# Kept powers one by one behind the normal steps, their high halves all by ScalarE, and small transfers in smaller groups

**Trace summary.** The page is one execution under the profiler, slowest core; times in us unless marked ns, Lnnn a source line. Parts: engine busy times, 40 slices in busy tenths (PEclk is TensorE's granted clock), DMA queues, the critical chain, the costliest instruction groups (busy, mean ns, idle before and its releaser), DMA issues.

```text
span 2257.5 us, 48571 instructions
## 1 busy us (share of the span) xinstructions
PE 2120.5 (94%) x17838; PEld 1650.4 (73%) x17838; DVE 1622.7 (72%) x3479; ACT 1598.3 (71%) x2594; POOL 1285.1 (57%) x1984
## 2 busy tenths in 40 slices
PE   4799999999999999999999999999999999999989
PEld 3588887878767777777877777777787777777754
DVE  6687877778777866777767777676777667666657
ACT  5577777777767776777766777776676767767757
POOL 3244555546456665765665566666655656556546
PEclk9999999999999999999999999999999999999999
DMA  5044544443565666656366665565525555554622
GB/s 195 20 79 71 79 80 81 80 85 63 119 122 106 136 121 138 122 120 126 67 130 138 128 130 101 126 142 117 116 53 109 110 98 108 105 95 75 117 57 75
DMA packets 592492, 233.62 MB, mean 103 GB/s; under 512 B 541024, under 2 KB 547936, under 8 KB 592224
## 3 DMA queue, kind: packets, MB, share of 16 engines
q1 hardware_dynamic: 592256, 230.53, 50.8%
HBM read 71.83 MB, written 19.92 MB: 41 GB/s over the span
## 4 chain that ended last, share of the span: by engine, by line
PE 60%; ACT 9%; issue 9%; DMA 8%; SPq 6%; POOL 4%; DVE 4%; ACTq 0%; DVEq 0%; POOLq 0%
PE acc L1730 13%; PE acc L1720 12%; PE acc L1721 12%; DMA kt<-kb 7%; PE sps L1545 3%; PE tps L1525 3%; PE acc L1525 3%; PE acc L1519 3%; POOL kb L1115 3%; PE tps L1596 3%; ACT ks L1299 3%; ACT kb L1297 2%; PE acc L1596 1%; PE tps L1560 1%; PE tps L1598 1%
## 5 line engine op out<-in xcount | busy, mean ns | idle before, releaser
L1115 POOL TENSOR_TENSOR kb<-ks,kb 128x512 f16<-128x512 f32 x504 | 593.3, 1183 | 628.0 <-DVE kb L839 548.6
L844 DVE TENSOR_TENSOR pl<-sps,ph 128x512 f16<-128x512 f32 x520 | 356.7, 686 | 251.4 <-ACT sps L1288 251.1
L1287 ACT ACTIVATE ph<-sps,esc 128x512 f16<-128x512 f32 x520 | 355.4, 684 | 223.1 <-PE sps L1545 209.5
L1720 PE MATMUL acc<-hth,ph 128*128 128x257 f16 x2080 | 491.6, 276 | 0.0
L1721 PE MATMUL acc<-htl,ph 128*128 128x256 f16 x2080 | 490.8, 275 | 0.0
L1720 PE MATMUL acc<-hth,kt 128*128 128x257 f16 x2016 | 475.5, 276 | 0.0
L1721 PE MATMUL acc<-htl,kt 128*128 128x256 f16 x2016 | 475.2, 275 | 0.0
L1299 ACT ACTIVATE ks<-ks,kbias,esc 128x512 f32<-128x512 f32 x504 | 393.8, 807 | 0.0
L1288 ACT ACTIVATE sps<-sps,esc 128x512 f32<-128x512 f32 x520 | 339.8, 653 | 0.0
L1730 PE MATMUL acc<-hth,pl 128*128 128x257 f16 x2080 | 320.4, 275 | 0.0
L1730 PE MATMUL acc<-hth,kt 128*128 128x257 f16 x2016 | 312.8, 277 | 0.0
(11 more groups left out here) (254 smaller groups left out, 3633.3 us busy)
## 6 DMA issues: line engine op xcount, KB each, us to landing
rt<-turned SPq DMA_DIRECT2D x96, 256.0 KB, 4.8
xt<-x SPq DMA_DIRECT2D x36, 512.0 KB, 4.2
xb<-x SPq DMA_DIRECT2D x32, 512.0 KB, 4.8
out<-zt SPq DMA_DIRECT2D x45, 256.0 KB, 2.8
kt<-kb SPq DMA_TRANSPOSE x504, 3.1
yb<-turned SPq DMA_DIRECT2D x36, 128.0 KB, 2.7
rt<-turned SPq DMA_DIRECT2D x72, 64.0 KB, 5.2
turned<-yb SPq DMA_DIRECT2D x12, 256.0 KB, 2.4
```

What stands on the lines that cost most here:

```text
L844: V.tensor_tensor(pl[:, v % SLOTS], sps[v % 2][:], ph[:, v % SLOTS], ALU.subtract).then_inc(pl_ok, 1)
L1115: tt(kb[:, m % KB_RING, 1], ks[:, m % KS_RING], kb[:, m % KB_RING, 0], ALU.subtract).then_inc(kl_ok, 1)
L1287: A(ph[:, v % SLOTS], sps[v % 2][:], ACT.Exp, scale=esc[:]).then_inc(ph_ok, 1)
L1720: mm(bank[:, 0:C + 1], high[:, q], hth[:, c * QT + q], start=(s8 == 0 and q == 0), stop=False)
```

**Old kernel.**

- median of 3 runs: 2257.42 us (2254.16 to 2261.38)
- the profiled execution, its own time: 2259.41 us
- its span: 2257.5 us
- granted clock of TensorE, mean: 0.985
- TensorE matmuls busy: 2120.5 us (94%)
- VectorE busy: 1622.7 us (72%)
- ScalarE busy: 1598.3 us (71%)
- GpSimd busy: 1285.1 us (57%)
- 16 DMA engines, queue of SyncE: 50.8%

**Computes.**

```python
# x: (4, 256, 64, 64) float32; per image 4096 positions
# layer 0
xn = group_norm(x)                       # 32 groups
f, g, h = Wq @ xn + bq, Wk @ xn + bk, Wv @ xn + bv   # 32, 32, 256 channels
s = einsum('bki,bkj->bij', f, g)         # 4096 x 4096 per image
beta = softmax(s, axis=1)
x = x + gamma * einsum('bci,bij->bcj', h, beta)
# layer 1
y = bn_relu(w1 @ group_norm(x))          # 32 channels
packed = y[rows] * y[cols]               # all 528 pairs of channels
x = x + bn_relu(w2 @ packed + b2)
```

**Change tried.** In the kept powers all four high halves are now made by ScalarE's own exp, so VectorE's copy is never called (`kept_high` returns at once), and one kept pair of exps stands behind each normal step (the fourth in the next tile's step 0) where before two pairs stood together at step 3. GpSimd's subtractions and SyncE's transposing DMAs (`turn`) move with them. The small transfers of `spread_two` and `rotate` are split into groups that are issued at different steps. Division, row copy, a few outputs, the transposition of the result and GpSimd's products move by some steps. No matrix product is added or dropped. In the diff the comments with engine names and the helpers' one-line summaries stand for their bodies.

```diff
-HIGH_BY_ACT = (0, 2)
+HIGH_BY_ACT = (0, 1, 2, 3)
...
             # SyncE: the helpers, split (their transfers are the same)
-            def spread_two(b, c):
...
+            def spread_high(b, c, e):      # 4 transfers, after qk_hi
+            def spread_low(b, c):          # 4 transfers, after qk_lo
...
-            def rotate(n):
...
+            def y_to_dram(n):              # wait y_ok; turned <- yb
+            def rotate_first(n):           # wait ql_ok, yd_in; yb <- turned (1 or 2), rt group 4 (3)
+            def rotate_groups(n):          # rt groups 0 to 3 (4 transfers)
...
             # SyncE: the loop of the attention
-                        tile = QT * (b * NCH + J) + t // NCH + 1
+                        tile = QT * (b * NCH + J) + t // NCH
...
-                        if t % NCH in (3, 5, 6, 7) and is_kept_tile(tile):
-                            turn(tile, (3, 5, 6, 7).index(t % NCH))
+                        if t % NCH in (2, 4, 6) and is_kept_tile(tile + 1):
+                            turn(tile + 1, t % NCH // 2 - 1)
+                        if t % NCH == 1 and is_kept_tile(tile):
+                            turn(tile, KEPT - 1)
...
-                        if t == 14 and b and n % 2:
-                            rotate(n)
+                        if odd and t == 14:
+                            rotate_first(n)
+                        if odd and t == 17:
+                            rotate_groups(n)
...
-                        if t == (21 if J else 25) and b and n % 2 == 0:
-                            rotate(n)
-                        if t == 24 and nxt:
-                            spread_two(b + 1, 2 * (J - 3))
+                        if even and t == (21 if J else 25):
+                            y_to_dram(n)
+                        if even and t == (23 if J else 27):
+                            rotate_first(n)
+                        if even and t == (25 if J else 29):
+                            rotate_groups(n)
+                        if nxt and t == (23 if J % 2 else 27):
+                            spread_high(b + 1, 2 * (J - 3), 0)
+                        if nxt and t == (25 if J % 2 else 29):
+                            spread_high(b + 1, 2 * (J - 3), 1)
+                        if nxt and t == (27 if J % 2 else 31):
+                            spread_low(b + 1, 2 * (J - 3))
...
             # VectorE
-                        if s8 in (3, 6) and is_kept_tile(tile + 1):
-                            kept_high(tile + 1, 1 if s8 == 3 else 3)
+                        if s8 in (3, 7) and is_kept_tile(tile + 1):
+                            kept_high(tile + 1, s8 // 2)
...
-                        if J and t in (5, 8):
-                            finish(G - 1, (t - 5) // 3, 1)
-                        if J and t in (6, 11):
-                            second_stats(G - 1, (t - 6) // 5, 1)
+                        if J and t in (6, 8):
+                            finish(G - 1, (t - 6) // 2, 1)
+                        if J and t in (7, 11):
+                            second_stats(G - 1, (t - 7) // 4, 1)
...
             # GpSimd
-                        if t % NCH in (2, 4, 5, 7) and is_kept_tile(tile):
-                            kept_low(tile, (2, 4, 5, 7).index(t % NCH))
+                        if t % NCH == 0 and is_kept_tile(tile - 1):
+                            kept_low(tile - 1, KEPT - 1)
+                        if t % NCH in (1, 3, 5) and is_kept_tile(tile):
+                            kept_low(tile, t % NCH // 2)
...
-                        if t >= 27 and b:
+                        if b and n % 2 and t in (0, 1, 3, 4):
+                            product(n - 1, (0, 1, 3, 4).index(t) + 1)
+                        if b and n % 2 == 0 and t == 31:
+                            product(n, 0)
+                        if b and n % 2 and t >= 27:
                             product(n, t - 27)
...
             # ScalarE
-                        if s8 in (3, 5, 7) and is_kept_tile(tile + 1):
-                            for r in {3: (0, 1), 5: (2,), 7: (3,)}[s8]:
-                                kept_powers(tile + 1, r)
-                        if s8 == 5:
-                            if t > 5 or J:
-                                divide(tile - 1)
-                            if tile + 1 < TILES:
-                                row_copy(tile + 1, acc[2])
+                        if s8 == 4 and (t > 4 or J):
+                            divide(tile - 1)
+                        if s8 == 6 and tile + 1 < TILES:
+                            row_copy(tile + 1, acc[2])
+                        if s8 in (2, 4, 6) and is_kept_tile(tile + 1):
+                            kept_powers(tile + 1, s8 // 2 - 1)
+                        if s8 == 0 and (t or J) and is_kept_tile(tile):
+                            kept_powers(tile, KEPT - 1)
+                        if (J, t) == (NCH - 1, NT - 1) and b < LASTB:
+                            kept_powers(tile + 1, KEPT - 1)
...
-                        if b and J and n >= 2 and t == 2:
+                        if b and J and n >= 2 and t == 4:
                             z_out(n - 2, 1, tps[1])
...
-                        if b and 1 <= n < SHARED - 1 and t == 16:
+                        if b and 1 <= n < SHARED - 1 and t == 18:
                             z_out(n - 1, 0, tps[1])
-                        if b and J % 2 == 0 and t == (20 if J else 24):
+                        if b and J % 2 == 0 and t == (22 if J else 26):
                             y_out(n, tps[1])
-                        if nxt and t == 23:
+                        if nxt and t == 25:
                             qk_high(b + 1, 2 * (J - 3), tps[1])
...
             # TensorE
-                        if J and t in (4, 7):
-                            if t == 4 and b and n >= 1:
+                        if J and t in (5, 7):
+                            if t == 5 and b and n >= 1:
...
-                            transposed(G - 1, (t - 4) // 3, 1)
+                            transposed(G - 1, (t - 5) // 2, 1)
```

More of the change, by code:

```diff
@@ L441, in spread @@
                 sp.dma_start(gst[32:64, keys_at(c)], qkl[par][64:96]).then_inc(fg_in[par], 16)
-            def spread_two(b, c):
+            def spread_high(b, c, e):
                 sp.wait_ge(qk_hi, qk_made(b, c))
+                at, to = slice((c + e) * CH, (c + e + 1) * CH), keys_at(b * NCH + c + e)
+                q, k = slice(64 * e, 64 * e + 32), slice(64 * e + 32, 64 * e + 64)
+                sp.dma_start(fst[0:32, b % 2, at], qkh0[q]).then_inc(fg_in[0], 16)
+                sp.dma_start(fst[32:64, b % 2, at], qkh0[q]).then_inc(fg_in[0], 16)
+                sp.dma_start(gst[0:32, to], qkh0[k]).then_inc(fg_in[0], 16)
+                sp.dma_start(gst[64:96, to], qkh0[k]).then_inc(fg_in[0], 16)
+            def spread_low(b, c):
+                sp.wait_ge(qk_lo, qk_made(b, c))
                 for e in range(2):
@@ L448, in spread_two @@
                     q, k = slice(64 * e, 64 * e + 32), slice(64 * e + 32, 64 * e + 64)
[L449 to L454, removed]
                     sp.dma_start(fst[64:96, b % 2, at], qkl0[q]).then_inc(fg_in[0], 16)
                     sp.dma_start(gst[32:64, to], qkl0[k]).then_inc(fg_in[0], 16)
-            def rotate(n):
-                if n % 2 == 0:
-                    sp.wait_ge(y_ok, y_made(n))
-                    sp.dma_start(turned.rearrange("e r n -> (e r) n"), yb0[:]).then_inc(yd_in, 16)
+            def y_to_dram(n):
+                sp.wait_ge(y_ok, y_made(n))
+                sp.dma_start(turned.rearrange("e r n -> (e r) n"), yb0[:]).then_inc(yd_in, 16)
+            def rotate_first(n):
                 if n:
@@ L468, in rotate @@
                     sp.dma_start(yb0[2 * MID * i:2 * MID * (i + 1)], turned[n % 2]).then_inc(rot_in, 16)
+                for r in range(3):
+                    sp.dma_start(rt0[32 * r:32 * r + 32, 4], turned[n % 2, TURNS:TURNS + 32]).then_inc(rot_in, 16)
+            def rotate_groups(n):
                 first = n % 2 * 2 * MID * CH
@@ L472, in rotate @@
                                  bass.AP(turned, first + k * CH, [[CH, 32], [4 * CH, 4], [1, CH]])).then_inc(rot_in, 16)
-                for r in range(3):
-                    sp.dma_start(rt0[32 * r:32 * r + 32, 4], turned[n % 2, TURNS:TURNS + 32]).then_inc(rot_in, 16)
             def turn(tile, r):
@@ L513, in _ @@
                     nxt = b < LASTB and 3 <= J <= 6
+                    odd, even = b and n % 2, b and n % 2 == 0
                     for t in range(NT):
-                        tile = QT * (b * NCH + J) + t // NCH + 1
+                        tile = QT * (b * NCH + J) + t // NCH
                         if b in (1, 2) and (J, t) in PASSES:
                             pass_through(*next(passing))
-                        if t % NCH in (3, 5, 6, 7) and is_kept_tile(tile):
-                            turn(tile, (3, 5, 6, 7).index(t % NCH))
```

(16 more changed lines are left out.)

**Estimate beforehand.** The prediction took TensorE to bound the kernel while the attention runs. From 2257 us it took off 45 us of idle time won and added 5 us for new ScalarE waits: 2217 us, range 2185 to 2265 us.

**After the run.** New time over old: 0.9667, so faster.

The kernel after takes 2182.07 us (median of 4 runs, 2180.71 to 2184.41) against 2257.06 us (4 runs); the ratio is 0.9667, 95% interval 0.9649 to 0.9685. That is just under the low end of the predicted range.

A forecast was written before the change was run, and what follows sets the result against it.

The forecast's parts named there:

- TensorE's own work is left alone, so the time has to come out of its idle pieces: In the attention, TensorE is busy 484.25 of 510 us; only its idle pieces can shorten the time.
- 5 us for new waits on ScalarE: Charge for 252 more exps of 811 ns, 204 us on ScalarE, said not to bound the average: 5 us.
- A little over half of the 83.8 us is won: Of TensorE's idle time behind the kept powers, 83.8 us in four groups, 45 us is won.
- four groups of TensorE's waits: TensorE's waits: 47.4 us on ScalarE's row-of-maxima copy, 17.8 on its division, 10.2 and 8.4 on VectorE's ks and mx.
- The bursts are split: On SyncE's queue, transposes share with bursts of small transfers that also carry waits; splitting them helps, no size of its own.
- five reasons: Division before the kept exp, kept pairs spaced two steps, earlier transposes, split bursts, VectorE's copy out of the chain.
- It takes VectorE's copy out of the chain to GpSimd: In the kept powers, removes the copy for which GpSimd sat idle 548.6 us; no gain of its own given.
- the 80% forecast: ScalarE's share over the 2050 us of attention goes from 70% to about 80%, below TensorE's 95%.
- The way to a slower time that the prediction gave: In tiles with the convolution's copies, exps delay normal powers: 0.5 us in each of 96 tiles, 2285 us; slower: 15%.

**Why the prediction was wrong.**

**The main cause.** SyncE's queue sent bursts of nine or twelve small transfers between the transposing DMAs of the kept powers. At the steps at which a transposing DMA was due next, a burst held it back, by 4.7 to 8.5 us: by its issues of 0.4 to 0.6 us each, and in even chunks also by a wait inside the burst for a write to DRAM, 26.1 us in all. ScalarE waited for its buffer and TensorE for ScalarE. With the small transfers split and moved to other steps alone (and GpSimd's products moved, which the later transfers need) the kernel takes 2185.5 us against 2257.6 us, ratio 0.967; the whole change gives the same, 0.9667. Moving the products alone gives only 0.9975. Putting the bursts back into the kernel after costs 31 us, and ScalarE's wait for the transposes rises from 40.1 to 115.6 us. How the gain divides among smaller groups, other steps and the wait for DRAM was not tried one by one. The traces speak against size alone: with the transfers split, eight of them still followed each other in 9 of the 12 even chunks, and TensorE idled at most 0.6 us behind each.

**"TensorE's own work is left alone, so the time has to come out of its idle pieces": the step that failed.** The forecast of 2217 us took 45 us of TensorE's idle time as won, charged 5 us for new waits, and had no other term. That part was nearly right: the time not busy fell by 47.3 us, from 137.0 to 89.7 us, against the 40 us forecast. But the busy time fell too, by 27.6 us, a term that the forecast put at nothing: from 2120.5 to 2092.9 us, with the same 17838 matmuls, as the granted clock rose from 0.985 to 0.996. These 27.6 us and the 7.3 us of idle time are the 35 us by which the forecast was off. Before, a stall of 2.7 us was followed by two microseconds at 1.2 GHz in which TensorE started 10 matmuls, and 20 in the next two. With stalls made on purpose in 16 tiles of the kernel after, by eight more exps in each, the busy time rose by 28.0 us with no matmul added, and the time not busy by 75 us. So ending a stall gives back the stall and a piece of the lower clock behind it: 0.58 us for each microsecond of stall in the change, 0.37 us with the longer made ones. The profile before already showed a granted clock of 0.98 from 1130 to 1640 us, where the prediction read only the busy times. The Trainium skill, "TensorE: Matmul & The Clock Gate", section "HAM oscillation — how this bites in real kernels", tells of a kernel that falls back to the slow clock in each wait for its data and starts each next step at it. The traces agree in part: behind all 16 made stalls the granted clock fell, but in the kernel before a wait of 2.7 us at 826 us left it at 1.00; 17 windows of 10 us in the attention were under 0.95 before and 4 after.

**"A little over half of the 83.8 us is won": too little, and by luck near the net.** The prediction counted four groups of TensorE's waits, for ScalarE's row copy and division and for VectorE's maxima and kept scores. They fell by 74.9 us, from 83.8 to 8.9 us (that the two spans also differ by 74.9 us is chance). A new wait of 29.8 us, of the transposition of the result for VectorE's `finish`, took back part. This wait was not foreseen. It is there in every kernel in which `transposed` and `finish` stand at their new steps (11.1 to 33.3 us) and in none with the old ones; that these two places cause it is not shown, as no run moved them alone.

**"The bursts are split": right, but one of five reasons where it was nearly the whole.** The prediction named the shared queue, and the waits that its bursts carry, and gave them no size. All of the spacing, the earlier transposes, the moved division and row copy and the second exp together add nothing to the split: 2185.5 us without them, 2182.1 us with them.

**"It takes VectorE's copy out of the chain to GpSimd": wrong as a gain.** GpSimd's 548.6 us of idle time for that copy bound nothing: in the kernel with the split transfers alone it still waited 537.7 us and the gain was whole. With the copy given back to VectorE in the kernel after, the time is 2168.3 us, ratio 0.9602 (0.9572 to 0.9632), 14 us faster than with the exp.

**"5 us for new waits on ScalarE": too small.** ScalarE's load was foreseen about right, 82% against the 80% forecast, 187 us more busy time against 204. But the extra exps cost 14 us in the kernel after, which takes 2168.3 us with two of the four high halves given back to VectorE, and 36 us alone on the kernel before (2293.7 us, ratio 1.0149). At 82% beside TensorE's 96% ScalarE is not the bound, but with the exps given back it waits for scores for 368.4 us and not 211.1 us, so it is ahead more often; that it catches up more slowly after each wait is the reading of these waits and not shown by itself. The way to a slower time that the prediction gave, ScalarE late for the normal powers, shows only in the kernel before with the exps alone: 24.8 us of TensorE waiting for `ph`, a wait that the kernel before does not have. In the whole change the other parts outweigh the exps: without them they are worth 89 us (2257.6 to 2168.3 us).

How the 17 us between the split alone and the whole change without the exp (2185.5 and 2168.3 us) divide among spacing, transposes and moved copies was not tried.

**What to carry to other kernels.**

Before moving work between engines, read the issuing queue between two transfers that a chain depends on. Count how long it is held, by issues and by waits inside it, and ask whether a transfer that somebody waits for is due right behind: here nine transfers at such a place brought stalls, and twelve at a place with three steps to spare brought little. Put a wait for DRAM some steps ahead of what needs it. Price a stall of TensorE at its length and the lower clock behind it, read from the granted clock in short windows. A long wait of an engine that nobody waits for, as GpSimd's 548.6 us here, is no gain, and buying it off with an exp on a busier engine costs.

**What the runs showed of the hardware.**

In the burst at 1204.97 us of the kernel before, issuing a small transfer took SyncE 0.42 to 0.59 us, and a transposing one took 1.23 us at least in the whole trace; the next issue stood behind it. The transposing DMA right behind a `rotate` burst landed after 5.3 us in the median of 24, against 3.1 us for all 504. In the Trainium skill, "Perfetto Trace Analysis", section "What "DMA-bound" means", such a slice of the issuing queue is descriptor generation and not the moving of data; the trace agrees in so far as the transpose issued at 1209.71 us held the queue for 1.25 us and landed after 5.17 us.

While TensorE stood for 2.7 us, to 1217.28 us, its granted clock fell to half, 1.2 GHz: the mean was 0.66 from 1216 to 1218 us, 0.50 from 1218 to 1220 us and 0.99 in the next two, with TensorE busy again from 1217.28 us on. A wait as long, at 826 us, left the clock at 1.00 until 834 us. After the longer made stall, from 1204 us on, the mean granted clock was 0.55 and 0.59 in the two windows of 4 us that follow the first.
